# Four raw output-weight slots, and the output product ahead of the projection, in a state-space scan

**Profile.** How to read it: one execution, slowest core, us unless ns; L and a number is a source line. 1 busy time by engine, 2 the same in 40 slices (tenths; PEclk the granted TensorE clock), 3 DMA queues, 4 the chain that set the end, 5 groups by cost and what they waited for, 6 DMA issues and landing times. The chain is left out here.

```text
span 1901.8 us, 28929 instructions
## 1 busy us (share of the span) xinstructions
PE 1717.6 (90%) x9420; PEld 1395.2 (73%) x9420; DVE 1209.1 (64%) x1848; ACT 1264.8 (67%) x2162; POOL 738.2 (39%) x785
## 2 busy tenths in 40 slices
PE   5997739999999998999899989998999899999839
PEld 4876527787878787878787878787878787878627
DVE  4665555666666676657665766666766575767763
ACT  3331214986788778867786778677867786788711
POOL 2553012353345434543453345344434344444530
PEclk9998769999999999999999999999999999999969
DMA  4310114323232323332333232322332332232221
GB/s 149 105 62 1 61 58 121 100 85 107 78 102 88 105 84 102 94 93 84 98 91 100 80 99 86 102 79 92 101 96 77 98 98 87 85 100 80 67 70 44
DMA packets 99607, 166.93 MB, mean 88 GB/s; under 512 B 11729, under 2 KB 50129, under 8 KB 98033
## 3 DMA queue, kind: packets, MB, share of 16 engines
q1 hardware_dynamic: 99440, 164.84, 27.3%
HBM read 158.51 MB, written 6.29 MB: 87 GB/s over the span
## 5 line engine op out<-in xcount | busy, mean ns | idle before, releaser
L217 PE MATMUL bank<-xh,w_h 128*128 128x512 f32 x1152 | 463.7, 403 | 12.1 <-SPq L1083 11.3
L218 PE MATMUL bank<-xl,w_h 128*128 128x512 f32 x1152 | 451.2, 392 | 5.3 <-issue 5.3
L219 PE MATMUL bank<-xh,w_l 128*128 128x512 f32 x1152 | 451.5, 392 | 0.0
L1186 POOL TENSOR_TENSOR m_z_l<-m_zg,m_z_h 128x512 fp32r<-128x512 f32 x128 | 189.2, 1478 | 561.5 <-ACT m_z_h L1288 561.5
L1240 ACT ACTIVATE m_mt<-m_mt,m_unit 128x128 f32<-128x128 f32 x1024 | 312.1, 390 | 0.0
L1165 POOL TENSOR_TENSOR w_l<-w_raw,w_h 128x512 fp32r<-128x512 f32 x142 | 184.4, 1298 | 300.3 <-ACT w_h L1207 300.3
L1319 DVE TENSOR_TENSOR acc<-acc,bank 128x512 f32<-128x512 f32 x128 | 87.9, 687 | 301.9 <-PE bank L219 286.1
L217 PEld LDWEIGHTS bank<-xh,w_h 128*128 128x128 f32 x1152 | 217.5, 189 | 65.9 <-SPq L1083 11.5
L217 PE MATMUL bank<-m_wo_h,m_z_h 128*128 128x512 f32 x512 | 211.3, 413 | 55.0 <-DVE m_wo_l L1337 50.0
L1309 DVE SCALAR_TENSOR_TENSOR m_xc<-bank,m_par_conv,m_xc 128x1020 f32<-128x1020 f32 (+2 forms) x192 | 244.6, 1274 | 21.2 <-ACT m_xc L1219 16.6
L219 PEld LDWEIGHTS bank<-xh,w_l 128*128 128x128 f32 x1152 | 217.1, 188 | 52.7 <-issue 6.3
(11 more groups left out here) (238 smaller groups left out, 2804.7 us busy)
## 6 DMA issues: line engine op xcount, KB each, us to landing
m_mt<-ncs_rows SPq DMA_DIRECT2D x128, 512.0 KB, 3.9
w_raw<-w_in SPq DMA_DIRECT2D x144, 256.0 KB, 3.2
m_e<-ecs_rows SPq DMA_DIRECT2D x128, 128.0 KB, 3.5
m_wo_raw<-w_out_in SPq DMA_DIRECT2D x64, 256.0 KB, 2.7
a_wo_raw<-wo_in SPq DMA_DIRECT2D x8, 1024.0 KB, 4.7
x<-x_in SPq DMA_DIRECT2D x8, 256.0 KB, 4.6
a_wq_raw<-wq_in SPq DMA_DIRECT2D x8, 256.0 KB, 3.4
e_wb_raw<-f_base SPq DMA_DIRECT2D x2, 1024.0 KB, 7.9
```

Source lines behind the costliest of these rows:

```text
L217: nc.tensor.matmul(out, ah, bh, start=first, stop=False)
L218: nc.tensor.matmul(out, ah, bl, start=False, stop=False)
L219: return nc.tensor.matmul(out, al, bh, start=False, stop=last)
L1186: nc.gpsimd.tensor_tensor(z_l[:, s % 2, :, :], zg[:], f(z_h[:, s % 2, :, :]), ALU.subtract).then_inc(zl_ready, 1)
```

**Old kernel.**

| what | value |
|---|---|
| median of 3 runs | 1904.71 us (1900.41 to 1908.31) |
| the profiled execution's own time, and its span | 1903.86 us, 1901.8 us |
| TensorE (PE) busy | 1717.6 us, 90% |
| ScalarE (ACT) busy | 1264.8 us, 67% |
| VectorE (DVE) busy | 1209.1 us, 64% |
| GpSimd (POOL) busy | 738.2 us, 39% |
| DMA, mean rate | 88 GB/s |

**Task.**

```python
proj = hidden_states @ in_proj_w.T                  # gate, x, B, C, dt
hBC = silu(causal_conv4(hBC) + conv_b)
x, Bm, Cm = split(hBC)                               # B, C: 8 groups of 128
dt = softplus(dt + dt_bias)
Gm = einsum('bclhn,bcshn->bclsh', Cch, Bch)
Y_diag = einsum('bclsh,bcshp->bclhp', Gm * Lmat, x_dt)      # within a chunk
Y_off = einsum('bclhn,bchpn->bclhp', Cch, states) * state_decay  # across
y = Y_diag + Y_off + D * x
var = mean(square(y), axis=-1)
y = y * rsqrt(var + EPS) * norm_w
y = y * silu(gate)
return y @ out_proj_w.T                              # 8192 -> 512
```

**Change tried.** The raw output weights get four slots in place of two, so a half's rows are all loaded ahead (from step 2 of the half before) and are scaled and split in one row at the head of step 1 on ScalarE and VectorE. On TensorE the output product of the step before is issued ahead of the step's projection instead of behind its first tile. The buffer `off` goes away: its product is written in place over `e`, whose next load waits for y instead.

```diff
-W_BUFS, WO_BUFS, ROW_BUFS = 3, 2, 4
+W_BUFS, WO_BUFS, ROW_BUFS = 3, CT, 4
...
-        off = sb("off", [P, CT, P])
...
 # sync, step
-                    if own(kind) and t == 1:
+                    if own(kind) and t == 2 and (half == 0 or kind != "last"):
                         for k in range(WO_BUFS):
                             sp.wait_ge(wo_split, wo_at(g, half, k))
-                            load_wo(g, half, k + WO_BUFS)
-                    if own(kind) and t == 2 and (half == 0 or kind != "last"):
-                        for k in range(WO_BUFS):
-                            sp.wait_ge(wo_split, wo_at(g, half, k + WO_BUFS))
                             load_wo(g + half, 1 - half, k)
...
-                        sp.wait_ge(off_ready, pair(g, s))
+                        sp.wait_ge(y_ready, at(g, s))
                         load_e(g, s + 4)
...
 # scalar, step
                     if own(kind) and t == 1:
-                        for k in range(WO_BUFS):
+                        for k in range(CT):
                             wo_high(g, half, k)
                     for m in EARLY[s]:
                         if has_tile(kind, m):
...
-                    if own(kind) and t == 1:
-                        for k in range(WO_BUFS, CT):
-                            wo_high(g, half, k)
...
 # vector, step
+                    if own(kind) and t == 1:
+                        for k in range(CT):
+                            wo_low(g, half, k)
                     if ahead(kind, s + 1) and s != STEPS - 1:
                         times_dt(g, s + 1)
-                    if own(kind) and t == 1:
-                        for k in range(WO_BUFS):
-                            wo_low(g, half, k)
...
-                            nc.vector.tensor_tensor(off[:], bank[:, 5, :].rearrange("p (c l) -> p c l", c=CT),
-                                                    e[:, s // 2 % 2, :, :], ALU.mult).then_inc(off_ready, 1)
+                            off = e[:, s // 2 % 2, :, :]
+                            nc.vector.tensor_tensor(off, bank[:, 5, :].rearrange("p (c l) -> p c l", c=CT), off,
+                                                    ALU.mult).then_inc(off_ready, 1)
...
-                            last = nc.vector.tensor_tensor(y[:], y[:], off[:], ALU.add)
+                            last = nc.vector.tensor_tensor(y[:], y[:], off, ALU.add)
...
-                        if t == 1:
-                            for k in range(WO_BUFS, CT):
-                                wo_low(g, half, k)
...
 # tensor, step
+                    if behind(kind, s - 1):
+                        add_up(g, s - 1)
                     todo = [m for m in PROJECTED[s] if has_tile(kind, m) and not (kind == "lead" and m == LEAD)]
                     if s == STEPS - 1:
                         for m in todo:
...
-                    if behind(kind, s - 1):
-                        add_up(g, s - 1)
                     if s != STEPS - 1:
                         for m in todo[1:]:
                             project(g, m, 0)
```

**Outcome.** The changed kernel takes 1858.78 us (median of 4 runs, 1858.48 to 1860.62) against 1904.32 us for the kernel before (median of 4 runs, 1900.41 to 1908.31). The profiled execution took 1858.76 us, its span is 1857.0 us.

A forecast was written before the change was run, and what follows sets the result against it. TensorE was taken to set the scan's pace; 50 us won, less 21, 2 and 5, makes 22 us, rounded down to a forecast of 1886 us, 8 times in 10 between 1866 and 1908 us.

The forecast's parts named there:

- 50 won: TensorE's wait in the scan for the output weights' last split row: 50.0 us over 16 places, 3.1 us each, can be won.
- rounding the 22 us down: The sum of 50 won less 21, 2 and 5 makes 22 us, rounded down because the last terms are estimates.
- 21 at the group's border: TensorE stands some 2.6 us at each group's border, uncovered by the moved product: 21 us in 8 groups.
- 2 in its middle: At the middle of a group the four scalings end about when asked for: 0.3 us each, 2 us.
- 5 in ordinary steps: Allowance of 5 us in all for steps where the low half of z does not fit the slack.
- the slack of an ordinary step: In a step with a convolution tile, z's low half comes 12.1 us after the projection's end, asked for after 12.3.
- its three terms, 5.1, 5.6 and 1.5 us: Time from the projection's end until the product, now ahead of the next projection, asks for z's low half: 12.3 us.
- 1.2 us had been taken off: ScalarE and VectorE no longer wait for the late product, so z's low half comes after 12.1 us, not 13.3.
- the strongest rival of the forecast: Low half of z 0.7 us or more late in some 112 projection steps: costs 80 us, about 1960 us; slower: 0.14.

**Why the prediction was right in direction and wrong in size.**

**The main cause.** The kernel became faster because TensorE no longer waits for late output weights: their four rows are loaded ahead and split in one row. With two raw slots TensorE stood 50.0 us for the last split row, in 16 places; after the change 4.7 us in one place. With only the output product put back in its old place and all else of the change kept, the kernel took 1830.18 us against 1909.54 us; with the product moved and two slots kept it took 1987.27 us. No run separates the four slots, the split in one row and the in-place product, but the wait's 50.0 us and the 26 us of clock behind it (below) make up 76 of these 79 us. The other half of the change, the move, is a loss: with the slots there it costs about 28.6 us (1830.18 to 1858.78, timed apart).

**The step that failed: "50 won".** The prediction priced the wait for the split row at its own idle time, 50 us. The wait cost more than itself, since TensorE was granted the lower of its two clock levels behind most of these waits (12 of the 15 that last over 3 us): behind one of 3.08 us the passes of the next product started 0.43 us apart instead of 0.23, and a window of 5 us had a granted clock of 0.50. Over 1300 us of the scan the mean granted clock was 0.98 before and 1.00 after, and TensorE's busy time for the same 9420 matmuls fell from 1717.6 to 1700.9 us. These 16.7 us are the part of the result that no term of the sum held. They are the larger part of the 27 us between the forecast of 1886 us and the measured 1858.78; 6 us more lie in the idle time (next paragraph), and 3 us in rounding the 22 us down. That the idle time brings the clock down was shown by filling the wait with 13 extra products that nothing needs: the kernel before then took 1878.66 us against 1909.54 us, with more work in it, and its clock in the stretch rose to 1.00; without the fill's 51 us TensorE was busy for 1691 us, 26 us less than before. So the lower clock behind these waits cost about 26 us in all. The changed kernel wins 16.7 of them: three of its own waits (2.63, 4.7 and 5.3 us) are followed by passes 0.43 us apart. The Trainium skill, "TensorE: Matmul & The Clock Gate", section "HAM oscillation — how this bites in real kernels", describes this pattern, a wait on each tile after which the next matmuls run at the lower clock, and puts the loss at half of the throttled time. The trace agrees on the size, as passes 0.43 us apart against 0.23 are close to a factor of two; here the lower clock followed 12 of 15 such waits and not every one.

**The sum of the idle time, near but with terms that missed.** Forecast was 22 us less idling (50 won, less 21 at the group's border, 2 in its middle and 5 in ordinary steps); it is 28.1 us less (184.2 to 156.1 us). Term by term: the wait for the split fell by 45.3 us.

**The border's new waits: 25.6 us against 21, near by luck.** The forecast was one wait of 2.6 us for VectorE's way back to the loop's head, in 8 groups. The wait for VectorE's sum is 2.6 us in the mean, as forecast, but it stands in 5 places only, 12.9 us. No term of the forecast held the other wait, for the scaled x, which the product had covered as well: 12.7 us more than before, in 8 places. The two errors cancel nearly. Also missed was that 10.9 us of issue time on TensorE at that same place (5.6 and 5.3 us in the kernel before) vanish into these waits, so the net loss of idle time is 14.7 us. With the product put back behind the projection in step 15 alone the kernel took 1835.18 us: that one step holds some 23.6 of the 28.6 us that the move costs. The border's price is more than its idle time too: behind the wait of 2.63 us for the accumulator the next product started at the lower clock in one group, and the kernel's window from 690 to 740 us has a granted clock of 0.93.

**The middle of a group, forecast as 2 us.** No wait is left in the ordinary halves; the 4.7 us are one place in the last group, the one where the kernel before waited longest (5.4 us).

**Right: the slack of an ordinary step.** The forecast was that the low half of z would be ready 12.1 us after the projection's end, just ahead of being asked for after 12.3 us (its three terms, 5.1, 5.6 and 1.5 us, add up to 12.2, and 12.2 us is what the trace of the changed kernel shows). In the two steps read it is ready after 10.5 and 11.3 us, 2.8 and 2.0 us earlier than in the step read before, where 1.2 us had been taken off. VectorE's waits for the product fell from 286.1 to 8.3 us; that this is what brings the half earlier is likely, not shown. TensorE's wait for the half grew from 5.1 to 8.5 us, and all 8.5 us lie in the last group, after its projections; in the ordinary steps the 5 us allowed were not needed. So the strongest rival of the forecast, that the half comes 0.7 us late in each of 112 steps and the kernel is slower, did not come about.

These parts add up. The fall of the wait for the split row, less the border's waits, plus the issue time, less the longer wait for the low half of z: 45.3 - 25.6 + 10.9 - 3.4 = 27.2 us of the 28.1 us of idle time are named, and with 16.7 us of clock they make 43.9 of the span's 44.8 us.

**What to carry to other kernels.**

Price a recurring wait of TensorE by its idle time and by what the granted clock does behind it; here the second was half as much again (26 us on 50), and windows with a clock below 1.00 behind the waits showed it in the trace of the kernel before. When a change joins two edits, put a time on each: here the buffers with the split in one row won 79 us alone, and the new order lost about 29 us of it. An instruction that looks movable may be covering something, here the scaling of x and the way back to a loop's head; look at what the other engines do while it runs.

**What the runs showed of the hardware.**

Two waits of the same length in one execution (3.08 and 3.09 us) were followed by the lower clock in one case and by the full clock in the other. Shorter waits did so more seldom and longer ones more often: behind the five waits of 2.35 to 2.81 us for the accumulator in the changed kernel the passes of the next product were 0.43 us apart once; with the product moved and two slots kept, they were so behind all 16 waits of 5.8 to 8.9 us for the split row.

The time of a run goes with the clock: seven runs of the kernel before took between 1899.87 us, with a mean granted clock of 0.957, and 1918.39 us, with 0.945; four runs of the kernel without these waits (the product put back in its old place, all else of the change kept) lay between 1827.73 and 1831.03 us.

In the places read, the way back to the loop's head took VectorE 3.25 us before and 3.76 us after from the end of its last instruction to its next one, without a wait that the profile shows (15.9 and 18.0 us over five passages).
